# Queries, keys and values of self attention as three products of rounded parts

**Profiler page.** One profiled execution on the slowest core, in us unless ns is written; L12 is line 12 of the kernel. 1 busy time (PEld: TensorE's weight loads), 2 busy tenths in 40 slices (PEclk: granted clock), 3 DMA queues, 4 the chain that ended last, 5 costly groups with the idle time before them and its releaser, 6 DMA issues.

```text
span 1292.8 us, 29943 instructions
## 1 busy us (share of the span) xinstructions
PE 1185.8 (92%) x9698; PEld 945.4 (73%) x9699; DVE 845.0 (65%) x2166; ACT 626.6 (48%) x1296; POOL 417.6 (32%) x711
## 2 busy tenths in 40 slices
PE   5487999999999999999999999999999726999998
PEld 3274778787777878787877778787877614888886
DVE  4727668677777777786777777776865664333332
ACT  3427355564647474655646474746553541222222
POOL 2310314142322314141423223141502413555554
PEclk9598999999999999999999999999999856999999
DMA  8502530303030321303030312213037401222221
GB/s 267 142 1 115 228 115 17 116 16 114 16 114 28 102 81 49 128 18 114 16 114 16 114 39 90 86 44 130 9 115 271 169 33 37 73 70 77 68 77 46
DMA packets 51769, 112.30 MB, mean 87 GB/s; under 512 B 7333, under 2 KB 38863, under 8 KB 44944
## 3 DMA queue, kind: packets, MB, share of 16 engines
q1 hardware_dynamic: 45456, 96.81, 22.0%
q0 software_dynamic: 5616, 14.43, 3.8%
q10 hardware_dynamic: 656, 0.52, 0.1%
HBM read 89.72 MB, written 22.94 MB: 87 GB/s over the span
## 4 chain that ended last, share of the span: by engine, by line
PE 75%; DVE 12%; ACT 5%; issue 5%; POOL 1%; DMA 1%; SPq 0%; DVEq 0%; ACTq 0%; POOLq 0%
PE bank L1601 68%; PE bank L1636 3%; DVE a_p L1358 2%; PE bank L1802 2%; ACT shared L862 2%; PE bank L1983 1%; ACT a_p L857 1%; DVE up_low L1168 1%; PE bank L1950 1%; DVE b_ql L1258 1%; DVE a_split L1285 1%; DVE a_split L1286 1%; DVE a_split L1284 1%; DVE a_ss L1295 1%; POOL shared L975 1%
## 5 line engine op out<-in xcount | busy, mean ns | idle before, releaser
L1601 PE MATMUL bank<-shared 128*128 128x256 f32 (+4 forms) x1728 | 319.1, 375 | 25.0 <-DVE shared L1528 12.2
L1601 PEld LDWEIGHTS bank<-shared 128*128 128x128 f32 (+2 forms) x1728 | 220.1, 166 | 85.5 <-issue 31.3
L1358 DVE TENSOR_TENSOR a_p<-a_p,eb 128x385 f32<-128x385 f32 x256 | 125.9, 555 | 74.2 <-ACT a_p L857 74.2
L1039 POOL TENSOR_SCALAR a_rz<-a_ms 128x2 f32<-128x2 f32 x16 | 3.1, 192 | 405.5 <-ACT a_sq L889 405.5
L857 ACT ACTIVATE a_p<-bank 128x385 f32<-128x385 f32 x256 | 105.1, 503 | 42.7 <-PE bank L1601 42.6
L1564 DVE TENSOR_TENSOR shared<-bank,shared 128x512 f32<-128x512 f32 x39 | 27.0, 691 | 94.1 <-ACT shared L924 94.1
L862 ACT ACTIVATE shared<-bank 128x512 f32<-128x512 f32 x128 | 66.1, 602 | 36.1 <-PE bank L1601 36.1
L1321 DVE TENSOR_REDUCE shared<-bank 128x2 f32<-128x512 f32 x128 | 79.4, 682 | 1.2 <-PE bank L1601 1.2
L1019 POOL TENSOR_TENSOR a_split<-a_sq,a_split 128x256 f16<-128x256 f32 x64 | 42.8, 700 | 103.0 <-ACT a_split L807 103.0
L1601 PE MATMUL bank<-down,shared 128*128 x312 | 73.7, 379 | 0.8 <-ACT shared L926 0.8
L1601 PEld LDWEIGHTS bank<-down,shared 128*128 128x128 f32 x312 | 59.0, 189 | 10.0 <-issue 1.0
(11 more groups left out here) (251 smaller groups left out, 2928.9 us busy)
## 6 DMA issues: line engine op xcount, KB each, us to landing
w_low<-low_w SPq DMA_DIRECT2D x44, 1024.0 KB, 4.8
up<-in_L_ffn_up_w SPq DMA_DIRECT2D x8, 1024.0 KB, 14.4
x_in<-in_x SPq DMA_DIRECT2D x16, 256.0 KB, 2.7
shared<-in_ctx SPq DMA_DIRECT2D x16, 256.0 KB, 3.0
rows_x<-shared SPq DMA_DIRECT2D x16, 256.0 KB, 5.9
rows_skip<-shared SPq DMA_DIRECT2D x16, 256.0 KB, 6.2
down<-in_L_ffn_down_w SPq DMA_DIRECT2D x8, 512.0 KB, 12.4
toep<-a_hT SPq DMA_DIRECT2D x1, 3072.0 KB, 10.2
```

The costliest lines, as they stand in the source:

```text
L1358: tt(a_p[:, n_ % NPA], a_p[:, n_ % NPA], eb[:, n_], ALU.mult).then_inc(sig["a_p"], 1)
L1601: return mm(out, lhsT=lhsT, rhs=rhs, start=first, stop=last, **kw)
```

**Starting point.**

| | before |
|---|---|
| median of 3 runs | 1295.29 us (1294.16 to 1297.6) |
| span of the profiled execution | 1292.8 us |
| PE busy | 1185.8 us (92%) |
| DVE busy | 845.0 us (65%) |
| ACT busy | 626.6 us (48%) |
| POOL busy | 417.6 us (32%) |
| chain that ended last | PE 75%, DVE 12%, ACT 5%, issue 5% |
| DMA, whole span | 112.30 MB, mean 87 GB/s |

**Task.**

```python
xn = _rms_norm(x, ln1_w)
q = (xn @ Wq).reshape(B, S, HEADS, HEAD_DIM)   # S = 256, 16 heads of 16
k = (xn @ Wk).reshape(B, S, HEADS, HEAD_DIM)
v = (xn @ Wv).reshape(B, S, HEADS, HEAD_DIM)
q = _normalize_kq(q)
k = _normalize_kq(k)
...
z = jax.nn.relu(z @ W1) @ W2
```

**Change tried.** From the fourth turn on, queries with keys and values are each made of three fp32r products: rounded rows by rounded weights, rounded rows by the weights' rest, and the rows' rest by rounded weights. ScalarE's evacuation of the transposed rows now rounds them (`a_xnT_hi`). VectorE makes their rest (`a_xnT_low`) in the tail of the turn before, between the statistics of `x1` and those of `c_x2`. The weights are rounded aside once in turn 1, and their parts go to DRAM and come back in turn 2: the rounded part over the weights, the rest (0.75 MB) under `a_qk`, where it is loaded again each turn once A's last hidden product has been made.

```diff
-SPLIT = ("w11", "w01", "w02",)
+SPLIT = ("w0", "w11", "w01", "w02")
+STAGED = (0, 0, 1, 0)
...
 # sync queue
+            if it.first == 1:
+                parts_out((0,))
             if it.first == SPLIT_FROM - 1:
...
+                sp.wait_ge(s_low_out["w0"], 16)
+                full(sp, it, "A.v")
+                sp.dma_start(weight_hi["w0"].bitcast(F32), hi_of["w0"].ap()).then_inc(s_round["w0"], 16)
+                parts_out((1,))
+                full(sp, it, f"A.s{H0 - 1}")
+                sp.dma_start(w0_low[:].bitcast(F32), low_of["w0"].ap()).then_inc(s_low_in["w0"], 16)
+                parts_out((2, 3))
...
+            if SPLIT_FROM <= it.first < B:
+                full(sp, it, "A.h3")
+                sp.dma_start(w0_low[:].bitcast(F32), low_of["w0"].ap()).then_inc(s_low_in["w0"], 16)
...
 # ScalarE
-            if A:
+            if A and it.first >= SPLIT_FROM:
+                copy(flat(a_xnT_hi[:]), full(act, it, "A.xn")[:]).then_inc(sig["a_xhi"], 1)
+            elif A:
                 evacuate(it, "A.xn", a_xnT[:].rearrange("p c s -> p (c s)"))
...
             if A:
+                if it.first == 1:
+                    round_aside((0,))
                 taken(act, it, "A.wo")
...
 # VectorE
                 stats(x1, b_st, b_mv, "b_stats", "b_mv", a)
+            if SPLIT_FROM - 1 <= it.first < B:
+                nxt = Turn(it.phase, it.k + 1) if it.count > 1 else Turn(it.phase + 1, 0)
+                rest(nxt, "A.xn", a_xnT_low[:], a_xnT_hi[:], "a_xhi")
             if Dd:
                 after(dve, "c_x2", dd)
...
             if it.first == 1:
                 fold_gain()
+                low_parts((0,))
...
 # TensorE
+        def split_rows_out(out, xT, xT_low, w, w_low, t, low_ready=None):
+
+            for part in (w, w_low):
+                for c in range(C):
+                    product(out, xT[:, c, tok(t)], part[:, c, :], c == 0 and part is w, False)
+            if low_ready:
+                low_ready()
+            for c in range(C):
+                ins = product(out, xT_low[:, c, tok(t)], w[:, c, :], False, c == C - 1)
+            return ins
...
-            if A:
+            if A and it.first >= SPLIT_FROM:
+                if it.first == SPLIT_FROM:
+                    pe.wait_ge(s_round["w0"], 16)
+                wait(pe, sig["a_xhi"], a - (SPLIT_FROM - 1) + 1)
+                wait(pe, s_low_in["w0"], (a - (SPLIT_FROM - 1)) * 16 + 16)
+                for t in range(T):
+                    split_rows_out(claim(pe, it, f"A.qk{t}")[:], a_xnT_hi, a_xnT_low, w0qk_hi, w0qk_low, t,
+                                   lambda: taken(pe, it, "A.xn") if t == 0 else None).then_inc(f_sem(f"A.qk{t}"), 1)
+            elif A:
                 taken(pe, it, "A.xn")
...
-                rows_out(it, "A.v", a_xnT, w0v)
...
+                if it.first >= SPLIT_FROM:
+                    ps = claim(pe, it, "A.v")
+                    for t in range(T):
+                        ins = split_rows_out(ps[:, t * D:(t + 1) * D], a_xnT_hi, a_xnT_low, w0v_hi, w0v_low, t)
+                    ins.then_inc(f_sem("A.v"), 1)
+                else:
+                    rows_out(it, "A.v", a_xnT, w0v)
```

More of the change, by code:

```diff
@@ L133 @@
     BANKS.setdefault(_bank, []).append(_job)
-SPLIT = ("w11", "w01", "w02",)
+SPLIT = ("w0", "w11", "w01", "w02")
 SPLIT_FROM = 3
+STAGED = (0, 0, 1, 0)
+W0_WORDS = C * 3 * D
+SPLIT_WORDS = {"w0": W0_WORDS, "w11": C * HID, "w01": C * HID, "w02": J * D}
 PHASES = [(0, 1, "P"), (1, 1, "PA"), (2, 1, "PAB"), (3, 1, "PABD"), (4, B - 4, "PABDC"), (B, 1, "ABDC"),
@@ L199, in _build @@
     rows_skip = nc.dram_tensor("rows_skip", (B * S, D), F32, kind="Internal")
-    hi_of = {name: nc.dram_tensor(f"rounded_{name}", (P, C * HID), F32, kind="Internal") for name in SPLIT}
-    low_of = {name: nc.dram_tensor(f"low_{name}", (P, C * HID), F32, kind="Internal") for name in SPLIT}
+    hi_of = {name: nc.dram_tensor(f"rounded_{name}", (P, SPLIT_WORDS[name]), F32, kind="Internal")
+             for name in SPLIT}
+    low_of = {name: nc.dram_tensor(f"low_{name}", (P, SPLIT_WORDS[name]), F32, kind="Internal")
+              for name in SPLIT}
     bank = [ctx.enter_context(nc.psum_tensor(f"bank{n}", [P, 512], F32)) for n in range(8)]
@@ L341, in _build, with doubles @@
     bias_max = [b_hT[:], b_p[:].rearrange("p n t s -> p (n t) s")[:, 0:H0 // 2]]
-    def doubles(stack, sizes, wanted):
-        made, at = {}, 0
+    def doubles(stack, sizes, wanted, under="under"):
+        made = {}
         for name, words in sizes:
[L350 to L356, removed]
+            for alias, shape in wanted.get(name, ()):
+                made[alias] = sbuf(stack, alias, shape, F32R)
+                words -= int(np.prod(shape[1:]))
+            if words:
+                sbuf(stack, f"{under}_{name}", [P, words])
         return made
@@ L364, in _build @@
     r1 = doubles(ctx, sizes, {
-        "w11": ("w11_hi", [P, C, HID]), "b_zT": ("d_qT_hi", [P, C, S]), "b_yT": ("d_qT_low", [P, C, S]),
-        "b_p": ("w11_low", [P, C, HID]), "b_hT": ("a_hT_low", [P, J, S]), "made0": ("made0", [P, C, HID])})
+        "w11": [("w11_hi", [P, C, HID])], "b_zT": [("d_qT_hi", [P, C, S])], "b_yT": [("d_qT_low", [P, C, S])],
+        "b_p": [("w11_low", [P, C, HID])], "b_hT": [("a_hT_low", [P, J, S])], "made0": [("made0", [P, C, HID])]})
     w11_hi, w11_low, d_qT_hi, d_qT_low, a_hT_low = (r1[n] for n in (
         "w11_hi", "w11_low", "d_qT_hi", "d_qT_low", "a_hT_low"))
-    made_low = [r1["made0"][:].rearrange("p a b -> p (a b)"), a_hT_low[:].rearrange("p a b -> p (a b)")]
+    stage = [r1["made0"][:].rearrange("p a b -> p (a b)"), a_hT_low[:].rearrange("p a b -> p (a b)")]
+    made_low = [stage[at][:, 0:SPLIT_WORDS[name]] for name, at in zip(SPLIT, STAGED)]
     pa = ExitStack()
@@ L378, in in_a @@
         return sbuf(pa, name, shape, dt)
-    w0qk = in_a("w0qk", [P, C, 2 * D])
-    w0v = in_a("w0v", [P, C, D])
+    w0_whole = in_a("w0", [P, W0_WORDS])[:]
+    w0qk = w0_whole[:, 0:C * 2 * D].rearrange("p (c n) -> p c n", c=C)
+    w0v = w0_whole[:, C * 2 * D:].rearrange("p (c n) -> p c n", c=C)
     w0o = in_a("w0o", [P, C, D])
@@ L436, in _build @@
         "a_squares": T, "a_sumsq": T, "a_rn": RN_STEPS, "a_hi": 2 * T, "a_lo_q": T, "a_lo_k": T, "a_p": H0,
-        "a_p_used": H0 // GROUP, "a_rec": 3 * C, "a_ms": T, "a_rz": 2, "a_xy": 1, "a_zhi": 1, "a_hhi": 4,
+        "a_p_used": H0 // GROUP, "a_rec": 3 * C, "a_ms": T, "a_rz": 2, "a_xy": 1, "a_xhi": 1, "a_zhi": 1, "a_hhi": 4,
         "b_loaded": 16, "b_stats": T, "b_mv": T, "b_norm": 2, "x1_kept": 1, "x1_kept2": 1, "b_xl": T, "b_hi": 2,
@@ L489, in _build @@
     by_head = d["L0_attn_Wo"].rearrange("(c h j d) n -> h j d c n", c=C, h=2, d=D0)
-    v_loads = [(w0v[:], w_view(d["L0_attn_Wv"]))]
+    v_loads = [(w0v, w_view(d["L0_attn_Wv"]))]
     v_loads += [(w0o[32 * j + 16 * h:32 * j + 16 * h + 16], by_head[h, j]) for h in range(2) for j in range(GROUP)]
@@ L534, in _build @@
     r2 = doubles(pr, in_pa, {
[L535 to L542, removed]
-    pr.close()
+        "w0": [("w0_hi", [P, W0_WORDS])],
+        "w01": [("w01_hi", [P, C, HID])], "w02": [("w02_hi", [P, J, D])], "a_xnT": [("a_zT_hi", [P, C, S])],
+        "a_qk": [("w01_low", [P, C, HID])], "a_p": [("w02_low", [P, J, D])], "a_yT": [("a_zT_low", [P, C, S])],
+        "a_hT": [("a_hT_hi", [P, J, S])]})
+    w0_hi, w01_hi, w02_hi, a_zT_hi, w01_low, w02_low, a_zT_low, a_hT_hi = (r2[n] for n in (
+        "w0_hi", "w01_hi", "w02_hi", "a_zT_hi", "w01_low", "w02_low", "a_zT_low", "a_hT_hi"))
+    a_xnT_hi = a_zT_hi
+    pr.close()
+    pq = ExitStack()
+    r3 = doubles(pq, in_pa, {"a_qk": [("w0_low", [P, W0_WORDS]), ("a_xnT_low", [P, C, S])]}, "below")
+    w0_low, a_xnT_low = r3["w0_low"], r3["a_xnT_low"]
+    pq.close()
+    w0qk_hi, w0qk_low = (w[:, 0:C * 2 * D].rearrange("p (c n) -> p c n", c=C) for w in (w0_hi, w0_low))
+    w0v_hi, w0v_low = (w[:, C * 2 * D:].rearrange("p (c n) -> p c n", c=C) for w in (w0_hi, w0_low))
+    weight = {"w0": w0_whole, "w01": flat(w01[:]), "w02": flat(w02[:]), "w11": flat(w11[:])}
+    weight_hi = {"w0": w0_hi[:], "w01": flat(w01_hi[:]), "w02": flat(w02_hi[:]), "w11": flat(w11_hi[:])}
     under_up = ExitStack()
@@ L667, in turn @@
             if it.first == SPLIT_FROM:
-                for name in SPLIT:
+                for name in SPLIT[1:]:
                     sp.wait_ge(s_low_out[name], 16)
                 full(sp, Turn(SPLIT_FROM - 1, 0), "A.out")
-                for name in SPLIT:
-                    sp.dma_start(flat(weight_hi[name][:]).bitcast(F32), hi_of[name].ap()).then_inc(s_round[name], 16)
+                for name in SPLIT[1:]:
+                    sp.dma_start(weight_hi[name].bitcast(F32), hi_of[name].ap()).then_inc(s_round[name], 16)
             if "P" in it.stages and it.first > 0:
@@ L681, in turn, with parts_out @@
                 sp.dma_start(c_in[:], of_batch(ctx_tiles, it.batch("A"))).then_inc(sig["b_loaded"], 16)
```

(38 more changed lines are left out.)

**Forecast.** VectorE's nearly unbroken chain to b_ql was taken to set the pace, with TensorE waiting on it. From 1295.3 us, minus 1.5 us gain, plus 2.5 us set-up: 1296 us, 8 times in 10 between 1288 and 1303 us.

**Effect.** The kernel needs nearly the same time, 0.45% more.

The kernel with the change takes 1302.84 us, median of 7 runs (1299.85 to 1304.48), against 1295.29 us (1294.16 to 1298.52, 7 runs too). The ratio is 1.0045, with a 95% interval of 1.0029 to 1.0061: some 4 to 8 us slower. The profiled execution has a span of 1302.5 us, 9.7 us longer than that of before.

A forecast was written before the change was run, and what follows sets the result against it.

The forecast's parts named there:

- No net gain from the products: Steady turns: nearly all of TensorE's 1.2 us becomes a longer wait for b_ql; gain 0 to 0.2 us a turn.
- The new subtraction fits into VectorE's gaps: Ahead of VectorE's chain to b_ql: one added subtraction of 0.6 to 0.7 us, absorbed by 0.63 us of idle time.
- TensorE's own saving: Query, key and value products: three rounded parts take about 1.2 us less a turn, at most 17 us in 14 turns.
- The weights' rest, reloaded each turn: Load asked for after the last hidden product: some 6 us to land, so it should not be waited for.
- The set-up: First turns: rounding the weights aside once, with copies out and back queued between the others, costs 1 to 4 us.
- VectorE's chain slipping by 0.4 us a turn: The rest doesn't fit VectorE's gaps: 5.6 us plus the first turns' cost, 1303 us; slower had chance 0.25.
- slower by more than 0.3%: Whole kernel: outcome given chance 0.25, beside 0.51 for within 0.3% and 0.24 for faster.
- half of TensorE's saving coming through: Steady turns: half of the time saved on TensorE shortens the kernel, giving 1288 us; faster had chance 0.24.

**Why the prediction held, and the one term it undersized.**

The main cause: the change made the kernel slower (1295.29 to 1302.84 us, ratio 1.0029 to 1.0061) because of one wait in the set-up, in turn 2. VectorE waited 6.74 us instead of 2.22 us for the rounded w11 (a feed-forward weight) to reach DRAM, since that 1 MB write was queued behind the 0.75 MB load of the rounded query, key and value weights and landed after 8.7 us instead of 5.2 us. With only that order turned round, the wait was 2.19 us and the kernel took 1297.48 us, 1.0004 times the kernel before (0.9988 to 1.0020). With the set-up alone, and the old float32 products in every turn, it took 1303.26 us, as much as the whole change. The wait itself grew by 4.5 us. That is most of the 5.7 us between the fastest executions (1294.16 and 1299.85 us), but not all of the 7.55 us between the medians.

- **No net gain from the products: right.** The prediction said that nearly all of TensorE's saving would become a longer wait for VectorE's subtraction b_ql, which frees a bank for the rough cross-attention scores. From VectorE's sum into `a_xl` after the output projection of turn 2 to that of turn 16, the 14 turns with the new products took 828.16 us, against 828.07 us before. Leaving out two thirds of the values' product as well left them at 828.16 us (one run), and the wait for b_ql rose from 0.4 to 1.3 us a turn.

- **The new subtraction fits into VectorE's gaps: right.** The prediction set 0.6 to 0.7 us against gaps of 0.38 and 0.25 us. With the change both gaps are closed and the turn is as long as before. It fits with nothing to spare: with the subtraction made twice, each turn was 0.60 us longer (one run).

- **TensorE's own saving: about half of what was summed.** The prediction reckoned 1.2 us a turn. In the turn shown, TensorE's two new idle stretches, for the rows' rest (0.31 us, where 0.5 us was forecast) and for b_ql (0.35 us), come to 0.66 us. The sum took the old products at their whole times, 3.69 and 1.89 us, and the new ones at the steps between starts. By steps the old ones took 3.53 us and, going by a like product just before the values (627.84 to 629.56), 1.72 us, which leaves 0.95 us. The rest went into a longer first step at each change from one kind of product to the other: 0.43 us for the values, where the sum had 0.24 us, and 0.57 us for queries and keys, where it had 0.48 us. It made no difference to the time, since VectorE sets the pace.

- **The weights' rest, reloaded each turn: right.** It lands 4.1 us after its issue (0.75 MB), and no wait of TensorE for it shows in a steady turn.

- **The set-up: the step that failed in size.** "Rounding the weights aside once, with copies out and back queued between the others, should cost 1 to 4 us". The mechanism was named, the queue, but not priced from the one place where VectorE stands still for a copy: 2.22 us before the change, 6.74 us after. Two profiled executions in which TensorE's float32 hidden products of turn 1 took the same 7.17 us can be set side by side: turn 2 took 64.48 us in the kernel before and 69.48 us with the set-up alone. The set-up costs 5.00 us there, of which the wait is 4.25 us (6.47 against 2.22 us); by the medians it costs 7.4 us (1303.26 against 1295.85 us, interval 4.1 to 10.1 us).

So 1296 us, no change, was forecast, and 1302.84 us measured, just inside the range of 1288 to 1303 us. That the range held is luck. Its upper end came from VectorE's chain slipping by 0.4 us a turn, which gives nearly the measured time but is not what happened. The case that came, slower by more than 0.3%, had been given a chance of 0.25. The lower end, half of TensorE's saving coming through, comes to 1288 us only with 1 us for the set-up; with the 2.5 us of the prediction's own sum it is 1289 us.

The Trainium skill, "DMA: Bandwidth & Descriptors", section "Queues, rings and completion order", says that each DMA engine takes the descriptors of one ring in the order in which they stand there. The trace agrees as far as it goes: the write issued 0.96 us behind the load landed 2.5 us after it (119.1 against 116.6 us), and took 3.5 us longer than the write with no such load before it. How much of that is order and how much is sharing of the engines, no run here separates.

One thing stays open. The profiled execution of the change shows 9.7 us, not 7.55 us, since TensorE ran its float32 hidden products of turn 1 at about half clock for longer: 9.77 us instead of 7.17 us. Two of the six profiled executions of this study show it; four don't, two of these with the very same set-up. Between the fastest executions the set-up alone costs 4.8 us (1298.98 against 1294.19 us), close to the 5.00 us of the profiles. Whether the change makes the slower executions more likely, and so adds to that in the median, was not settled.

**What to carry to other kernels.**

Price a one-time set-up by the engine that will stand still for it: look up which transfers it waits for, and what the new code puts ahead of them in the same queue. A load that isn't needed until the next turn goes behind the write that somebody waits for now; here that order alone was worth 1303 against 1297 us. And before a busy engine's work is cut, double and remove work on the engines that it hands over to: 0.9 us a turn off TensorE was worth nothing here, 0.6 us onto VectorE cost 0.6 us a turn (one run each), though TensorE was 91% busy and VectorE 66%.

**What the runs showed of the hardware.**

The same 32 float32 matmuls took 7.17 or 9.77 us in turn 1, depending on when TensorE's granted clock rose from half to full (the 2.4 GHz level): it was 1.00 from 70 us on in four profiled executions, and 0.57 to 0.59 from 70 to 75 us in two. In those two the clock had also been up earlier, 0.78 to 0.80 from 55 to 60 us, where the others show 0.50, and had fallen again to 0.50 from 65 to 70 us, after TensorE had been busy for 2.4 of the 5 us from 60 to 65 us (2.8 to 2.9 us in the others). With the same set-up, turn 2 took 69.48 and 69.76 us in two executions of the first kind, and 74.04 and 73.85 us in the two of the second: some 4 us between executions.

A 1 MB write to DRAM landed 5.2 us after its issue with no load right ahead of it (the kernel before, and the order turned round), and 8.7 to 9.4 us after it in the four kernels in which it was issued right behind a 0.75 MB load.
